# Queries and keys divided on GpSimd, and four stages behind attention rewritten

## The edit

Attention: for sequences 1 to 7 GpSimd, not VectorE, makes the bf16 parts of queries and keys (two casts, two subtractions, two casts, two subtractions, three copies); VectorE still does it for sequence 0. First slots: one sequence after the other, steps of up to four sequences interleaved in an unrolled schedule, features packed in three chunks of 128 for two tiles instead of four of 96; a column of 1e-3 beside `x` gives the epsilon term; normed slots are written to `yn` at once. Second slots: unrolled, three buffers of weights, one full matmul of 128 rows and one of 64 for each half of the columns instead of two of 96. Second dispatch: the same packing in pairs of groups. Combination: no stage any more. Its bias is a product of `mix_t` and `b2`, put on TensorE behind the experts, its row products accumulate onto that, and the rows of the last first expert go from SBUF to SBUF without HBM.

```diff
             def scale(n, banks=FRONT):
                 dve.wait_ge(S["rms_rooted"], n + 1)
-                dve.wait_ge(S["part3"], 2 * n)
+                dve.wait_ge(S["rem1"], 2 * n)
...
-            def split(n):
-
-                both = lambda v, which: v[:, :, :].rearrange("p (t w h) d -> p t w h d", t=TPS, w=2)[:, :, which]
-                dve.wait_ge(S["weighted"], 2 * n + 2)
-                dve.wait_ge(S["filled"], 6 * n)
+            def split_first():
+
+                dve.wait_ge(S["weighted"], 2)
...
+            def split(n):
+
+                pool.wait_ge(S["weighted"], 2 * n + 2)
+                pool.wait_ge(S["filled"], 6 * n)
+                nc.gpsimd.nop(nofuse=True)
+                for which, slot in ((0, 0), (1, 5)):
+                    nc.gpsimd.tensor_copy(slots(which, slot), both(qk, which)).then_inc(S["part1"], 1)
+                pool.wait_ge(S["part1"], 2 * n + 2)
+                for which, slot in ((0, 0), (1, 5)):
+                    nc.gpsimd.tensor_tensor(both(rem, which), both(qk, which), slots(which, slot),
+                                            ALU.subtract).then_inc(S["rem1"], 1)
+                pool.wait_ge(S["rem1"], 2 * n + 2)
+                nc.gpsimd.nop(nofuse=True)
+                for which, slot in ((0, 1), (1, 0)):
+                    nc.gpsimd.tensor_copy(slots(which, slot), both(rem, which)).then_inc(S["part2"], 1)
+                pool.wait_ge(S["part2"], 2 * n + 2)
+                for which, slot, part2 in ((0, 5, 1), (1, 2, 0)):
+                    nc.gpsimd.tensor_tensor(slots(which, slot), both(rem, which), slots(which, part2),
+                                            ALU.subtract).then_inc(S["part3"], 1)
+                for to, of in ((2, 0), (4, 0), (3, 1)):
+                    nc.gpsimd.tensor_copy(slots(0, to), slots(0, of)).then_inc(S["q_copied"], 1)
+
             def prologue():
                 weigh(0)
                 weigh(1)
+                split(1)
 
             def body(n, s, first=False, stat=True, make=True, fill=True):
                 if make:
                     weigh(n + 2)
+                    split(n + 2)
...
+            def make_slots(n):
+                pe.wait_ge(S["disp_kept"], n + 1)
+                pe.wait_ge(S["slots_normed"], GPS * n)
+                for t in range(TPS):
+                    for half in range(2):
+                        rows = slice(GROUP * half, GROUP * (half + 1))
+                        last = nc.tensor.matmul(g.ps[SLOTS[half]][:, AND_ONE(t)], disp[n % 2][rows, t, :],
+                                                x[n % NX][rows, AND_ONE(t)], start=True, stop=True)
+                last.then_inc(S["slots_made"], 1)
...
+            turn(0)
+            for n in range(BATCH + 4):
+                if 0 <= n - 1 < BATCH:
+                    turn_disp(n - 1)
+                if n < BATCH:
+                    logits(n)
+                if n + 1 < BATCH:
+                    turn(n + 1)
+                if 0 <= n - 3 < BATCH:
+                    turn_means(n - 3)
+                if 0 <= n - 1 < BATCH:
+                    turn_comb(n - 1)
+                if 0 <= n - 1 < BATCH:
+                    make_slots(n - 1)
+                if 0 <= n - 2 < BATCH:
+                    make_means(n - 2)
...
+            keep(0)
+            root(1)
+            for n in range(BATCH + 4):
+                if 0 <= n - 2 < BATCH:
+                    squares(n - 2)
+                    root_slots(n - 2)
+                if 0 <= n - 3 < BATCH:
+                    keep_mean_rows(n - 3)
+                if n + 1 < BATCH:
+                    keep(n + 1)
+                if n < BATCH:
+                    disp_exp(n)
+                    comb_exp(n)
...
+            for n in range(BATCH + 4):
+                if 0 <= n - 1 < BATCH:
+                    keep_disp(n - 1)
+                if n < BATCH:
+                    maxima(n)
+                if 0 <= n - 2 < BATCH:
+                    norm_slots(n - 2)
+                if 0 <= n - 1 < BATCH:
+                    keep_comb(n - 1)
+                if 0 <= n - 3 < BATCH:
+                    keep_means(n - 3)
+                if n < BATCH:
+                    invert(n)
+                if n + 4 < BATCH:
+                    row_stats(n + 4)
...
+            for n in range(1, 3):
+                if n == 1:
+                    pool.wait_ge(S["weighted"], 1)
+                make_x(n)
+            for n in range(BATCH):
+                scale_comb(n)
+                if n + 3 < BATCH:
+                    make_x(n + 3)
...
+                means = g.means_t[:, :, k, :, :].rearrange("p c g m -> p c (g m)")
                 for b in range(2):
-                    for c in range(2):
-                        last = nc.tensor.matmul(g.ps[4 * s + b][:, 0:2 * DIM], mean_k[s][:, c, :],
-                                                weight[s][:, c, b * 2 * DIM:(b + 1) * 2 * DIM],
-                                                start=(c == 0), stop=(c == 1))
-                last.then_inc(S["made"][s], 1)
-
-            def turn(i, s):
-                pe.wait_ge(S["normed"][s], i + 1)
-                pe.wait_ge(S["kept_v"][s], i)
-                pe.wait_ge(S["kept_s"][s], i)
+                    nc.tensor.matmul(g.ps[MADE(k) + b][:, 0:COLS], means[:, 0, :], weight[:, b * COLS:(b + 1) * COLS],
+                                     start=True, stop=False)
+                for b, part in ((0, slice(0, REST)), (1, slice(REST, P))):
+                    last = nc.tensor.matmul(g.ps[MADE(k) + b][:, 0:COLS], means[part, 1, :],
+                                            weight[part, 2 * COLS:3 * COLS], start=False, stop=True)
+                last.then_inc(S["made"], 1)
...
+            def keep(k):
+
+                dve.wait_ge(S["turned"], k + 1)
+                cols = slice(k * E2 * MEAN, (k + 1) * E2 * MEAN)
+                for part, to, c, of, odd in ((0, slice(0, P), 0, slice(0, P), 0),
+                                             (1, slice(REST, P), 0, slice(0, REST), 1),
+                                             (2, slice(0, P), 1, slice(0, P), 1),
+                                             (1, slice(0, REST), 1, slice(REST, P), 0)):
+                    nc.vector.tensor_copy(
+                        g.se2_t[to, part, :, cols].rearrange("p q (e m) -> p e q m", e=E2),
+                        g.ps[TURN[c]][of, :].rearrange("p (e q o m) -> p e q o m", e=E2, o=2, m=MEAN)[:, :, :, odd, :]
+                        ).then_inc(S["kept"], 1)
...
-                for gr in range(GPS):
-                    for c in range(2):
-                        last = nc.tensor.matmul(
-                            g.ps[LOGITS][:, gr * P:(gr + 1) * P], yn_t[n % W][:, c, gr * P:(gr + 1) * P],
-                            g.se2_t[:, c, n * GPS + gr, :], start=(c == 0), stop=(c == 1))
+                for q in range(PAIRS):
+                    for odd in range(2):
+                        nc.tensor.matmul(g.ps[LOGITS[odd]][:, q * P:(q + 1) * P], yn_t[n % W][:, q, 2 * odd, :],
+                                         g.se2_t[:, 2 * odd, n * PAIRS + q, :], start=(q == 0), stop=False,
+                                         skip_group_check=True)
+                for q in range(PAIRS):
+                    for odd, part in ((0, slice(0, REST)), (1, slice(REST, P))):
+                        last = nc.tensor.matmul(g.ps[LOGITS[odd]][:, q * P:(q + 1) * P], yn_t[n % W][part, q, 1, :],
+                                                g.se2_t[part, 1, n * PAIRS + q, :], start=False, stop=True,
+                                                skip_group_check=True)
...
-                for c, rows, feats in ((0, slice(0, P), slice(0, P)), (1, slice(0, REST), slice(P, DIM)),
-                                       (1, slice(REST, P), slice(P, DIM))):
-                    for gr in range(GPS):
-                        last = nc.tensor.matmul(g.ps[INPUTS[c]][rows, gr * P:(gr + 1) * P],
-                                                g.yn[:, n * GPS + gr, feats], disp[n % W][:, gr, :],
+                for gr in range(GPS):
+                    nc.tensor.matmul(g.ps[INPUTS[0]][:, gr * P:(gr + 1) * P], g.yn[:, n * GPS + gr, 0:P],
+                                     disp[n % W][:, gr, :], start=True, stop=True)
+                for gr in range(GPS):
+                    for rows in (slice(0, REST), slice(REST, P)):
+                        last = nc.tensor.matmul(g.ps[INPUTS[1]][rows, gr * P:(gr + 1) * P],
+                                                g.yn[:, n * GPS + gr, P:DIM], disp[n % W][:, gr, :],
                                                 start=True, stop=True)
...
+        def move_rows(eng, n, members):
+
+            for m in members:
+                eng.dma_start(g.yn[n * MEAN + m:n * MEAN + m + 1, :, :],
+                              rows[n % ROWS][m * NGROUPS:(m + 1) * NGROUPS, :]).then_inc(moved, 16)
...
+            for n in range(LAST, N):
```

(138 more changed lines are left out.)

674 lines of the change are left out of this document (254 added, 420 removed).

## The program it belongs to

```python
# tokens (8, 256); y, h: (8, 256, 192); all float32
y = emb[x] + pos
y = layernorm2d(y + softmax((y@Wq+bq) @ (y@Wk+bk).T) @ (y@Wv+bv) @ Wo + bo, ln1_w, ln1_b)
h = layernorm2d(y + gelu((y@W1+b1)@W2 + b2), ln2_w, ln2_b)
# attention block: 12 heads of 16
a = layernorm(h); q, k, v = split(a @ qkv_w.T + qkv_b); q = rms_norm(q, q_norm_w); k = rms_norm(k, k_norm_w)
h = h + softmax(q @ k.T / 4) @ v @ proj_w.T + proj_b
# hierarchical soft mixture of experts; groups of 64 tokens, E1=8, S1=16, E2=4, m=4
xn = l2norm(layernorm(h)) * sqrt(192) * gamma_in;  phi = l2norm(slots1) * sqrt(192)
logits1 = xn @ phi.T                                  # per group: 64 tokens x 128 slots
disp1 = softmax(logits1, over tokens); comb1 = softmax(logits1, over slots)
yn = l2norm(disp1.T @ xn) * sqrt(192) * gamma2        # 128 slots per group
se2 = l2norm(mean4(yn) @ w_slot2) * sqrt(192)         # second slots, per first expert
logits2 = yn @ se2.T; disp2, comb2 = softmax over its rows, over its columns
u = (disp2.T @ yn) @ w1 + b1;  v, gate = split(u);  o = (v * gelu(gate)) @ w2 + b2   # 32 experts
h = h + comb1 @ (comb2 @ o)
```

## Baseline

| | |
|---|---|
| median of 3 runs | 701.97 us (698.33 to 703.11) |
| the profiled execution | 702.88 us, span 701.1 us |
| TensorE matmul, weight load | 574.3 us (82%), 469.3 us (67%) |
| VectorE, ScalarE, GpSimd busy | 383.4 us (55%), 299.5 us (43%), 69.8 us (10%) |
| stretch 80 to 262 us (attention): TensorE, VectorE, GpSimd busy of 182 us | 148.28, 141.38, 6.92 us; granted clock 0.86 |
| stretch 380 to 420 us (first slots): TensorE, VectorE, ScalarE busy of 40 us | 28.51, 21.71, 29.47 us; granted clock 0.75 |
| stretch 420 to 460 us (mostly second slots): the same | 32.48, 15.72, 24.26 us; granted clock 0.93 |
| stretch 460 to 500 us (second dispatch): the same | 35.68, 19.04, 17.83 us; granted clock 0.81 |
| stretch 500 to 680 us (end of second dispatch, experts): TensorE busy of 180 us | 169.45 us; granted clock 0.99 |
| stretch 680 to 702 us (combination): TensorE busy of 22 us | 10.15 us; granted clock 0.66 |
| the combination's row products on TensorE (line 2014), in all | 10.2 us |
| VectorE groups that divide queries and keys (lines 1020, 1023, 1030, 1033, 1041) | 5.0, 8.2, 5.0, 8.2, 8.1 us |

### One profiled run, no edit

How to read it: one execution, slowest core, us unless ns; L and a number is a source line. 1 busy time by engine, 2 the same in 40 slices (tenths; PEclk the granted TensorE clock), 3 DMA queues, 4 the chain that set the end, 5 groups by cost and what they waited for, 6 DMA issues and landing times. The chain is left out here.

```text
span 701.1 us, 12206 instructions
## 1 busy us (share of the span) xinstructions
PE 574.3 (82%) x4294; PEld 469.3 (67%) x4294; DVE 383.4 (55%) x960; ACT 299.5 (43%) x855; POOL 69.8 (10%) x90
## 2 busy tenths in 40 slices
PE   6497997387989989897566877969998999999935
PEld 5386786253666666664365654559987999999934
DVE  2117636658899999986257452435652333333315
ACT  1123432243566566654157775735563222222211
POOL 5682000001000000000000000000000000000004
PEclk9799898665999999999577779968999999999986
DMA  9300000000000000000090003300005999999412
GB/s 320 94 0 2 1 0 1 0 0 1 1 2 2 0 0 0 2 1 1 7 332 0 1 0 93 110 0 1 3 1 216 377 313 322 315 320 284 69 40 91
DMA packets 19656, 58.25 MB, mean 83 GB/s; under 512 B 2627, under 2 KB 9397, under 8 KB 19478
## 3 DMA queue, kind: packets, MB, share of 16 engines
q1 hardware_dynamic: 13366, 47.84, 19.4%
q0 software_dynamic: 1056, 4.73, 3.8%
q10 hardware_dynamic: 5184, 5.02, 2.3%
HBM read 52.86 MB, written 4.72 MB: 82 GB/s over the span
## 5 line engine op out<-in xcount | busy, mean ns | idle before, releaser
L1930 DVE SCALAR_TENSOR_TENSOR ex_act_t<-banks,b_sb,ex_gelu 128x128 f32<-128x128 f32 x128 | 36.1, 345 | 95.6 <-ACT ex_gelu L1913 95.6
L1913 ACT ACTIVATE ex_gelu<-banks,b_sb 128x128 f32<-128x128 f32 x128 | 36.6, 369 | 100.7 <-PE banks L1887 100.7
L1882 PE MATMUL banks<-slots_t,w 128*128 128x128 f32 x512 | 62.5, 275 | 1.0 <-PEq L1606 1.0
L1882 PEld LDWEIGHTS banks<-slots_t,w 128*128 128x128 f32 x512 | 61.2, 192 | 1.4 <-issue 1.3
L1074 DVE TENSOR_REDUCE att_max<-banks 128x4 f32<-128x1024 f32 x48 | 58.6, 1221 | 2.2 <-PE banks L736 1.3
L924 ACT ACTIVATE att_prob<-banks 128x1024 f32<-128x1024 f32 x48 | 49.1, 1023 | 16.6 <-PE banks L759 16.6
L1900 PE MATMUL banks<-w,ex_act_t 128*128 128x192 f32 x256 | 50.2, 339 | 0.6 <-DVE ex_act_t L1930 0.6
L1900 PEld LDWEIGHTS banks<-w,ex_act_t 128*128 128x128 f32 x256 | 40.7, 189 | 4.6 <-DVE ex_act_t L1930 0.9
L1887 PE MATMUL banks<-slots_t,w 64*128 64x128 f32 x512 | 37.2, 285 | 0.0
L736 PE MATMUL banks<-k_t,q_t 96*128 96x256 bf16 x192 | 31.0, 287 | 4.3 <-DVE att_max L1074 4.1
L774 PE MATMUL banks<-att_prob,val 128*32 128x256 f32 x384 | 28.6, 419 | 7.0 <-ACT att_prob L924 6.8
(11 more groups left out here) (231 smaller groups left out, 1171.1 us busy)
## 6 DMA issues: line engine op xcount, KB each, us to landing
w<-in_w SPq DMA_DIRECT2D x32, 768.0 KB, 7.4
w<-in_w2e SPq DMA_DIRECT2D x32, 384.0 KB, 8.1
w_slot<-in_w_slot SPq DMA_DIRECT2D x8, 576.0 KB, 4.5
rows_scratch<-ex_rows ACTq DMA_DIRECT2D x32, 96.0 KB, 6.4
yn_all<-rows_scratch POOLq DMA_DIRECT2D x8, 384.0 KB, 7.2
out<-co_final SPq DMA_DIRECT2D x8, 192.0 KB, 1.9
wk_t<-in_wk_t ACTq DMA_DIRECT2D x1, 579.0 KB, 5.1
wq_t<-in_wq_t SPq DMA_DIRECT2D x1, 579.0 KB, 5.5
```

The lines of the kernel that those rows point to most:

```text
L1882: nc.tensor.matmul(bank[:, j * P:(j + 1) * P], g.w1[e][:, first + j * P:first + (j + 1) * P], x[:, 0, :], start=(j == 0), stop=False, skip ...
L1913: nc.scalar.activation(gelu[n % 2][:, j * P:(j + 1) * P], gate_bank(n)[:, j * P:(j + 1) * P], ACT.Gelu_apprx_tanh, bias=g.t["b1"][:, n, HB ...
L1930: nc.vector.scalar_tensor_tensor(out=act_t[n % 2][:, j * P:(j + 1) * P], in0=value_bank(n)[:, j * P:(j + 1) * P], scalar=g.t["b1"][:, n, j ...
```

## A guess before measuring

VectorE was taken to pace attention, lockstep first slots, and TensorE second slots and second dispatch. Gains of 10 (attention), 10 (first slots), 4, 9 and 6 (end) sum to 39 us, so 663 us, range 648 to 680.

## Measured

New time over old: 0.9629, so faster.

The changed kernel takes 674.75 us (median of 4 runs, 673.18 to 676.08) against 700.7 us before (median of the 4 runs beside it, 698.33 to 703.11): a ratio of 0.9629, 95% interval 0.9586 to 0.9672, so 26 us or 3.7% less. The profiled execution took 673.18 us, the least of the four, and spans 671.4 us; the one before took 702.88 us, close to the most of its runs. So the two profiled executions lie 29.7 us apart, somewhat more than the medians.

What follows compares the result with a forecast made beforehand.

Steps and rivals of the forecast that it cites:

- attention's 10 us: Attention: moving the division, near 4.4 us a sequence, off VectorE wins 1.8 us in each of some six sequences, 10 us.
- an end of the forecast size: After the last expert's rows: bias products cover the rows' move; 27.2 us becomes about 21 us, 6 us less.
- the chain of maxima through TensorE: Attention: with VectorE down to 17.4 us, this chain opens again, so only 1.8 us a sequence is counted.
- slow rival: Attention: GpSimd two times slower on strided pieces, slowing VectorE; period 28 us, total near 712 us; slower given 0.03.
- The three stages between, forecast 23 us: First slots, second slots and second dispatch: gains of 10, 4 and 9 us.
- First slots, forecast 10 us: First slots: interleaving sequences instead of lockstep gives 6.2 us a sequence instead of 8.6, with a longer ramp; 10 us less.
- Second slots and second dispatch, forecast 13 us: Both stages: TensorE is busy, so fewer passes count; less VectorE's extra copies, 4 us and 9 us won.
- the quarter that I took for it: Logits: eight 96-row products become four full and four paired half ones, saving a quarter of 19.5 us.

## Looking back

### Why the prediction was right in sum and wrong in parts

The forecast was 663 us in a range of 648 to 680 us, and 674.75 us was measured: the direction and the range held, but the gain was 26 us instead of 38 us. The main cause of the gain is the rewritten stages behind attention. Of the 29.7 us between the two profiled executions 12.3 us come from the end, 16.5 us from first slots, second slots and second dispatch together, and none from the division's move. With the new end alone in the old kernel the ratio was 0.9828 (12 us less); with the old attention in the changed kernel it was 0.9579, no worse than the 0.9629 of the whole change. Which part of the rewriting of the three stages between won how much, no run takes apart.

That the range held is in part luck: attention's 10 us did not come and the three stages gave 6.5 us less than forecast, while the end gave 6.3 us more. With an end of the forecast size the time would have been about 681 us, outside the range.

**Attention, forecast 10 us, measured none: the step that failed.** The forecast read from VectorE's gapless timeline that VectorE set the pace, that 4.4 us a sequence would leave it, and that 1.8 us of them would be won before the chain of maxima through TensorE became the limit. The first is so, and the second nearly. With the division on VectorE, taking three of the four products for the values from TensorE left the period at 21.7 us, where it was 21.8 us; and with the division gone VectorE's busy time fell from 21.2 to 17.5 us of 22 us. The third was wrong: the other limit lay only 0.3 us below. With the division gone from both engines the period was 21.55 us, and TensorE's work with the answers that it waits for sets it: at the same period, with GpSimd dividing without a collision, the same products taken away brought it to 20.96 us. TensorE was busy there for 20.2 of 22 us, and the waits that were left do not go when VectorE is relieved, among them 0.62 us for ScalarE's probabilities and 0.56 us for `x`. The forecast had taken TensorE's room from a mean, 148.28 of 182 us from 80 us on, and attention begins only at 133.8 us, so 54 us of it are the token mixer. But the busy share of one period would not have put the forecast right either: 20.0 of 22 us leave 2.0 us, about what was forecast. The waits had to be followed one by one, or the work left out once.

**GpSimd's share in the port, not in the sum.** The forecast allowed for contention only in its slow rival, with GpSimd two times slower. GpSimd was fast enough: 7 us a sequence for all eleven operations, 9 to 12 us were estimated. But its casts start 1 us before VectorE makes `x`, for which TensorE waits, and so its subtractions run beside it. One of the two `att_x` operations took 1.02 instead of 0.37 us, TensorE's wait rose from 0.56 to 1.21 us, and the period to 22.2 us. Held back until `x` was made, the same division gave 21.55 us, as good as none. So 0.3 us of limit won and 0.65 us of collision lost make the period 0.4 us longer than with VectorE's own division, and the stage as a whole comes out at 215.5 us against 214.7 us before and 216.0 us with the old attention in the changed kernel: no gain in either comparison that is clear of the differences between executions.

The Trainium skill, "SBUF — State Buffer", section "Who interferes with whom", states that VectorE and GpSimd share one pair of ports, that with VectorE in a two-port mode the first to issue has the pair for its whole instruction while the other "fully blocks", and that a VectorE instruction with two inputs in SBUF contends with a GpSimd instruction that reads SBUF. The trace agrees, though it does not name the mode: 1019 ns is 367 ns and 652 ns more, less than one GpSimd subtraction of 978 ns, and the slow operation on `x` ended at 230.71 us, just behind the subtraction that had begun ahead of it and ended at 230.60 us. The maxima's reductions, which read PSUM, keep their 1.22 us.

**The end, forecast 6 us, measured 12.3 us: products priced at a low clock.** The forecast took 9 us for the bias products and 9 us for the row products, from the 10.2 us of the old row products. Those had run at a granted clock of 0.50 and 0.66, after TensorE had been idle from 673.5 to 684.4 us. At 1.00 either set takes 5.42 us. The bias products are over before the rows land (TensorE still waits 1.69 us), so the end is 6.6 us of moving rows, 5.4 us of products and 2.9 us of last addition and store. Before, these were 10.5 us of rows going through HBM and back, 13.4 us of products, with a wait of 3.1 us for the bias additions between their halves, and 3.3 us: the products gave 8.0 of the 12.3 us, the move 3.9 us. The bias products also keep the clock: without them TensorE was idle for 7.13 us and the row products took 7.75 us.

The Trainium skill, "TensorE: Matmul & The Clock Gate", section "HAM oscillation — how this bites in real kernels", tells of products that start cold after each wait for data. The rows of the old combination, at 0.50, and the run without the bias products, at 0.69, are such cases. The section gives the cold clock as half of the full one; an estimate by it for the old first half, 5.77 us at 0.50, is 2.9 us at the full clock, and both halves together took 5.42 us there.

**The three stages between, forecast 23 us, measured 16.5 us.** Together first slots, second slots and second dispatch took 183.7 us before and 167.2 us after. In five other profiled executions with the same new code in them they took 167.1 to 167.6 us, and in two 171.2 us; with the old code and the new end they took 182.5 us. How the gain falls on the single stages is less sure, as stretches of low clock lie in one stage or the next: with the old attention ahead, the same new code took 2.7 us less in first slots (62.7 us) and 2.8 us more in second dispatch (68.9 us).

**First slots, forecast 10 us, measured 7.6 us.** The forecast had 6.2 us a sequence; it is 5.87 us. What is missing is one step of 9.1 us, whose second half has a granted clock of 0.52 (370 to 375 us), and a start that is half cold. With the old attention ahead of it the same code had a granted clock of 1.00 in that place, and the step took 6.4 us.

**Second slots and second dispatch, forecast 13 us, measured 8.9 us.** In second slots the period fell from 3.8 to 3.2 us, but VectorE, with four copies of 1.79 us in all and a normalisation of 0.96 us, nearly fills it now, and as the transposes run two steps behind, the stage ends 6.9 us after its last normalisation begins instead of 3.2 us. In second dispatch TensorE's work fell from 7.1 to 6.5 us a sequence and the period from 7.38 to 6.96 us, which is 2.8 us over the stage; the rest came of a start that is 3.6 us shorter, at a granted clock over the stage of 0.92 instead of 0.89, and with the old attention ahead (0.88) most of that was not there. The four products of 64 rows do run in pairs, as their eight instructions take 0.72 us where the eight of 128 rows take 1.11 us. But a sequence's logits fell only from 2.00 to 1.76 us, an eighth and not the quarter that I took for it.

### What to carry to other kernels

An engine without gaps is a limit, but what it is worth to relieve it is the distance to the next limit. The busy share of the other engines in one steady period, not over the stage, gives the most that can be won (2.0 us here, with TensorE busy for 20.0 of 22 us); what was won with the work left out of both engines was 0.3 us. So leave the work out once and time it before moving it, and ask of each wait of the next engine whether it would go. When work moves to GpSimd, look at which VectorE operations it will then run beside, and start it behind the one that TensorE waits for. Take the price of products from rows at the clock that they will have, and put idle-time work such as a bias product into a wait, where it is free and keeps the clock. And compare stages by their sum too, where the clock changes: the same code took 62.6 to 67.5 us in first slots from one profiled execution to another.

### What the runs showed of the hardware

A wait of TensorE that is longer by half a microsecond went with a lower clock in some executions and not in others. In the changed kernel the wait for `x` was 1.21 us, and the periods were 22.2 us in its profiled execution, with a granted clock of 1.00. In that of the kernel that leaves out only the bias products, far behind attention, the same wait was followed by 384-column products of 2.83 us instead of 1.56 us:

```profile
206.04 0.64 PE L674 MATMUL banks<-ident,att_x 128*96 128x128 f32 x4 [1.21 <-DVE att_x L1002]
...
207.36 2.83 PE L686 MATMUL banks<-qkv_t_sb,xt 96*128 96x384 f32 x4 [0.23 <-ACT xt L877]
```

The granted clock was 0.92 there, and the periods were 23.8 us. In the seven profiled executions, each of another kernel, in which `x` met none or next to none of GpSimd's division, the wait was 0.56 to 0.65 us, and the granted clock stayed at 1.00 from 198 to 286 us. That the wait is the cause is likely, as the low clock began right behind it, but no run changed it alone.
